# GpSimd multiplies the first 14 outputs by their gates and copies the second rows of the last two blocks; its queue is reordered

**Profiler page.** The page is one execution under the profiler, slowest core; times in us unless marked ns, Lnnn a source line. Parts: engine busy times, 40 slices in busy tenths (PEclk is TensorE's granted clock), DMA queues, the critical chain, the costliest instruction groups (busy, mean ns, idle before and its releaser), DMA issues. The chain is left out here.

```text
span 184.9 us, 5187 instructions
## 1 busy us (share of the span) xinstructions
PE 160.4 (87%) x1306; PEld 153.6 (83%) x1306; DVE 122.0 (66%) x569; ACT 94.4 (51%) x311; POOL 111.5 (60%) x168
## 2 busy tenths in 40 slices
PE   6999899999999999779999999999979999993000
PEld 6887889999999989678999898999979999992000
DVE  4612767868898999868998876844454555644073
ACT  3012863567767843875286646556446656560000
POOL 8872003526587798877858781787787775666000
PEclk9999999999999999999999999999999999999555
DMA  3999940699992139573757767967788784171594
GB/s 70 284 282 319 364 168 0 167 177 344 358 305 83 46 101 262 157 198 88 204 181 178 217 171 211 230 204 206 220 268 260 239 236 142 44 254 47 138 390 168
DMA packets 33949, 36.89 MB, mean 200 GB/s; under 512 B 4104, under 2 KB 23376, under 8 KB 33792
## 3 DMA queue, kind: packets, MB, share of 16 engines
q1 hardware_dynamic: 30528, 30.04, 57.6%
q0 software_dynamic: 2912, 6.44, 10.2%
q10 hardware_dynamic: 480, 0.08, 0.2%
HBM read 28.83 MB, written 7.71 MB: 198 GB/s over the span
## 5 line engine op out<-in xcount | busy, mean ns | idle before, releaser
L1201 ACT ACTIVATE hidden<-bank,b_c 128x128 f32<-128x128 f32 x156 | 44.3, 369 | 28.6 <-PE bank L1495 28.5
L603 POOL DMA_INDIRECT o_rows<-weighted,dest x39 | 37.6, 963 | 16.0 <-DVE weighted L961 8.6
L1495 PE MATMUL bank<-h_t,win_w 128*128 128x128 f32 x312 | 41.6, 277 | 0.4 <-DVE h_t L939 0.4
L1510 PE MATMUL bank<-w_sb,hidden 128*128 x312 | 41.4, 278 | 0.2 <-issue 0.2
L598 POOL DMA_INDIRECT pair_rows<-rows,slot x32 | 31.7, 992 | 14.5 <-issue 8.6
L1495 PEld LDWEIGHTS bank<-h_t,win_w 128*128 128x128 f32 x312 | 37.9, 192 | 0.7 <-DVE h_t L939 0.6
L1510 PEld LDWEIGHTS bank<-w_sb,hidden 128*128 128x128 f32 x312 | 37.8, 192 | 0.8 <-issue 0.6
L1141 ACT ACTIVATE hidden<-bank,bi_c 128x128 f32<-128x128 f32 x88 | 24.4, 375 | 11.6 <-PE bank L1398 11.6
L958 DVE TENSOR_TENSOR biased<-bank,b_all 128x128 f32<-128x128 f32 x39 | 11.3, 289 | 22.8 <-PE bank L1510 19.7
L1398 PE MATMUL bank<-x_t,win_w 128*128 (+1 forms) x176 | 23.0, 278 | 1.1 <-DVE x_t L735 0.7
L1416 PE MATMUL bank<-wo_sb,hidden 128*128 x176 | 23.2, 275 | 0.0
(11 more groups left out here) (227 smaller groups left out, 228.8 us busy)
## 6 DMA issues: line engine op xcount, KB each, us to landing
win_w<-in_L_cond_exp_w_dram SPq DMA_DIRECT2D x39, 256.0 KB, 3.2
win_w<-in_L_cond_Wi_dram SPq DMA_DIRECT2D x22, 256.0 KB, 7.4
pairs<-pair_rows SPq DMA_DIRECT2D x39, 65.0 KB
wo_sb<-in_L_cond_Wo_dram SPq DMA_DIRECT2D x8, 256.0 KB, 5.8
w_sb<-in_L_cond_exp_w_dram SPq DMA_DIRECT2D x8, 256.0 KB
o_all<-o_rows SPq DMA_DIRECT2D x4, 512.0 KB, 5.5
y_rows<-y SPq DMA_DIRECT2D x11, 128.0 KB
o_all<-in_x_dram SPq DMA_DIRECT2D x4, 256.0 KB, 5.0
```

Source lines behind the costliest of these rows:

```text
L603: pool.indirect_dma_start(o_rows, bass.IndirectOffsetOnAxis(dest[:, w:w + 1], 0), weighted[:, w % OUTS, :], None).then_inc(o_stored[w % OU ...
L1201: A.activation(hidden[:, w % 3, ft * P:(ft + 1) * P], bank[w % 2][:, ft * P:(ft + 1) * P], ACT.Relu, bias=b1_flat[:, bass.ds(bias, FT)][:, ...
L1495: last = mm(bank[w % 2][:, ft * P:(ft + 1) * P], win_w[:, (NW + w) % RING, ft * P:(ft + 1) * P], h_t[:, w % 3, :], start=True, stop=True)
L1510: last = mm(bank[3 + w % 2][:, 0:D], hidden[:, w % 3, ft * P:(ft + 1) * P], w2_sb[:, bass.ds(expert, FF)][:, ft * D:(ft + 1) * D], start=( ...
```

**Starting point.**

| what | value |
|---|---|
| median of 3 runs | 187.75 us (186.26 to 189.57) |
| profiled execution: its own time, and its span | 186.69 us, 184.9 us |
| PE, VectorE (DVE), ScalarE (ACT), GpSimd (POOL) busy | 87%, 66%, 51%, 60% |
| GpSimd: 39 stores of outputs, 32 scatters of pairs | 37.6 us (963 ns each), 31.7 us (992 ns each) |
| VectorE: 39 bias additions, 39 multiplies | 11.3 us (289 ns), 12.5 us (321 ns) |
| chain that ended last: last store from issue to landing, then the load of the rows | 2.22 us, 4.19 us |

**Reference program.**

```python
def layer0(x, idx, Wi, bi, Wo, bo, gamma, beta):         # x: 64 samples x 32 tokens x 128, one of 8 experts per sample
    h = gelu(einsum('bsh,bhi->bsi', x, Wi[idx]) + bi[idx][:, None])
    r = einsum('bsi,bih->bsh', h, Wo[idx]) + bo[idx][:, None] + x
    return layernorm(r) * gamma[idx][:, None] + beta[idx][:, None]

def layer1(x, subject_ids, ...):                         # mixture of 8 experts, two of them per token
    h = time_norm(layernorm(x) * ln_g + ln_b)            # second norm: over the 32 tokens of a sample
    h_flat = (h * gamma_s + beta_s).reshape(-1, 128)     # gamma_s, beta_s from a small network of the subject
    gates, idx = top_k(softmax(h_flat @ router_w), 2)
    gates = gates / gates.sum(-1, keepdims=True)
    hid = relu(einsum('nd,edf->nef', h_flat, exp_w1) + exp_b1)
    eout = einsum('nef,efd->ned', hid, exp_w2) + exp_b2
    return x + (the two chosen rows of eout, each times its gate, summed)
```

**Patch.** GpSimd gets the gate multiply of windows 0 to 13 in front of each of these stores; VectorE keeps it for windows 14 to 38. The bias sum has four buffers instead of two, and VectorE waits for GpSimd's multiply of window w-4 before it adds the bias of w. TensorE's second product waits for the bias addition instead of the multiply. In blocks 3 and 4, ScalarE copies a token's row once, and GpSimd makes the second copy just before the scatter that sends it. GpSimd's list is reordered from block 3's scatters to store 14.

```diff
+    BY_POOL = 14
+    COPIED = 3
...
-        biased = sb("biased", [P, 2, D])
+        biased = sb("biased", [P, 4, D])
...
+        def weighted(w):
+            return (s["weighted_pool"], w + 1) if w < BY_POOL else (s["weighted_ready"], w - BY_POOL + 1)
...
             # load_pairs(w), SyncE
                 if w >= 8:
-                    sp.wait_ge(s["weighted_ready"], w - 7)
+                    sp.wait_ge(*weighted(w - 8))
...
             # scatter(b, first, last), GpSimd
+                    if b >= COPIED and k:
+                        own.link(G_.tensor_copy(rows[:, TILE_AT[b] + t, k, 0:D], rows[:, TILE_AT[b] + t, 0, 0:D]))
                     pool.indirect_dma_start(pair_rows, bass.IndirectOffsetOnAxis(slot[:, at:at + 1], 0),
                                             rows[:, TILE_AT[b] + t, k, :], None).then_inc(scattered[b], 16)
 
             def store_out(w):
-                pool.wait_ge(s["weighted_ready"], w + 1)
+                if w < BY_POOL:
+                    pool.wait_ge(s["biased_ready"], w + 1)
+                    if w >= OUTS:
+                        pool.wait_ge(o_stored[w % OUTS], 16 * (w // OUTS))
+                    G_.tensor_scalar(outs[:, w % OUTS, :], biased[:, w % 4, :], pairs[:, w % 8, D + 1:D + 2], None, ALU.mult)\
+                        .then_inc(s["weighted_pool"], 1)
+                pool.wait_ge(*weighted(w))
                 pool.indirect_dma_start(o_rows, bass.IndirectOffsetOnAxis(dest[:, w:w + 1], 0),
-                                        weighted[:, w % OUTS, :], None).then_inc(o_stored[w % OUTS], 16)
+                                        outs[:, w % OUTS, :], None).then_inc(o_stored[w % OUTS], 16)
...
             scatter(3, 0, 2)
             root2(10)
-            scatter(3, 2, 8)
+            scatter(3, 2, 4)
+            store_out(1)
+            scatter(3, 4, 6)
+            store_out(2)
+            scatter(3, 6, 8)
+            store_out(3)
+            store_out(4)
             root_time(4)
-            store_out(1)
-            store_out(2)
-            scatter(4, 0, 1)
-            store_out(3)
-            scatter(4, 1, 4)
-            for w in range(4, 33):
+            for w in range(5, 11):
+                store_out(w)
+            for i in range(4):
+                scatter(4, i, i + 1)
+                store_out(11 + i)
+            for w in range(15, 33):
                 store_out(w)
             gather_y()
...
             # weigh(w), VectorE
+                own.join()
+                if w >= 4:
+                    dve.wait_ge(*weighted(min(w - 4, BY_POOL - 1)))
                 dve.wait_ge(s["down2_done"], w + 1)
-                own.link(V.tensor_tensor(biased[:, w % 2, :], bank[3 + w % 2][:, 0:D], b2_all[:, bass.ds(bias, D)], ALU.add))
-                if w >= OUTS:
+                V.tensor_tensor(biased[:, w % 4, :], bank[3 + w % 2][:, 0:D], b2_all[:, bass.ds(bias, D)], ALU.add)\
+                    .then_inc(s["biased_ready"], 1)
+                if w >= BY_POOL:
+                    dve.wait_ge(s["biased_ready"], w + 1)
                     dve.wait_ge(o_stored[w % OUTS], 16 * (w // OUTS))
-                V.tensor_scalar(weighted[:, w % OUTS, :], biased[:, w % 2, :], pairs[:, w % 8, D + 1:D + 2], None, ALU.mult)\
-                    .then_inc(s["weighted_ready"], 1)
+                    V.tensor_scalar(outs[:, w % OUTS, :], biased[:, w % 4, :], pairs[:, w % 8, D + 1:D + 2], None, ALU.mult)\
+                        .then_inc(s["weighted_ready"], 1)
...
             # copy_rows(b), ScalarE
+                k = 1 if b >= COPIED else K
-                A.copy(rows[:, at + n - 1, :, 0:D], bank[7][:, E:E + D].unsqueeze(1).to_broadcast([P, K, D]))\
+                A.copy(rows[:, at + n - 1, 0:k, 0:D], bank[7][:, E:E + D].unsqueeze(1).to_broadcast([P, k, D]))\
...
             # down2(w), TensorE
                 if w >= 2:
-                    pe.wait_ge(s["weighted_ready"], w - 1)
+                    pe.wait_ge(s["biased_ready"], w - 1)
```

More of the change, by code:

```diff
@@ L274, in build @@
         OUTS = 12
-        weighted = sb("weighted", [P, OUTS, D])
+        outs = sb("outs", [P, OUTS, D])
         y_all = sb("y_all", [P, TPP * D])
@@ L286, in build @@
             win2_ready win2_mm win2_out
-            pairs_turned h_t_ready relu_done down2_done weighted_ready y_all_landed summed out_stored"""
+            pairs_turned h_t_ready relu_done down2_done biased_ready weighted_pool weighted_ready y_all_landed summed out_stored"""
         s = {name: sem(name) for name in names.split()}
@@ L1171, in copy_rows @@
                 act.wait_ge(s["lead_ready"], b + 1)
-                A.copy(rows[:, at + n - 1, :, 0:D], bank[7][:, E:E + D].unsqueeze(1).to_broadcast([P, K, D]))\
+                k = 1 if b >= COPIED else K
+                A.copy(rows[:, at + n - 1, 0:k, 0:D], bank[7][:, E:E + D].unsqueeze(1).to_broadcast([P, k, D]))\
                     .then_inc(s["tile3_copied"], 1)
-                A.copy(rows[:, at:at + n - 1, :, 0:D], bank[6][:, 0:(n - 1) * (E + D)]
-                       .rearrange("p (t c) -> p t c", t=n - 1)[:, :, E:].unsqueeze(2).to_broadcast([P, n - 1, K, D]))\
+                A.copy(rows[:, at:at + n - 1, 0:k, 0:D], bank[6][:, 0:(n - 1) * (E + D)]
+                       .rearrange("p (t c) -> p t c", t=n - 1)[:, :, E:].unsqueeze(2).to_broadcast([P, n - 1, k, D]))\
                     .then_inc(s["rows_copied"], 1)
```

**Outcome.** The kernel now needs 9.5% more time.

The changed kernel took 203.64 us (median of 10, 202.07 to 208.74) against 186.08 us of the kernel before (median of 10, 183.93 to 189.57): the ratio is 1.0955, with a 95% interval of 1.0887 to 1.1023. It is 17.6 us slower by the medians.

The account below looks back on a forecast made before the run. The prediction took TensorE to bound the second layer, with GpSimd the other full queue; of two overlapping delays (about 5 and 9 us) the larger stays: 187.75 + 9 = 196.8 us, range 190.5 to 202.5.

Parts of the forecast that it names:

- the price of a store on GpSimd: GpSimd's stores 4 to 13 ahead of block 4's last scatter: about 1.6 us each, 10 x 1.6 in all.
- an addition: Scatter near 135 us, 2.2 us to land, about 2 to load window 21: turned near 138 instead of 128.72.
- what is lost behind a late window: After window 21 on TensorE: the 9 us delay stays unchanged to the end, with nothing added; stores catch up.
- TensorE is the limit and has no slack to give back: Second layer after 115 us: TensorE runs without gaps at 1.9 us a window, so any delay moves the end.
- the delays by the root and by the scatters overlap, and the larger stays: Block 4: about 5 us by root and loads, 9 us by the last scatter; only 9 us counts.
- the smaller delay: Block 4's root starts near 113 instead of 106.84 us, loads of windows 10 to 12 wait; TensorE loses about 5 us.
- a multiply on GpSimd: Each of 14 multiplies on GpSimd takes 0.3 us plus little waiting, estimated from a 128x128 iota of 0.34 us.
- The rival that the prediction named, 189.5 us,: Multiplies and copies fit GpSimd's 0.30 us gaps, TensorE runs ahead before 105 us, window 21 only 2 us late; within 2%: 0.10.

**Why the prediction was wrong.**

It said slower, and the kernel is slower by the way it named; but it gave 9 us (196.8 us, at most 202.5), and 17.6 us were measured (203.64). What failed are sizes in its sum: the price of a store on GpSimd, an addition, and what is lost behind a late window, which it put at nothing.

**The main cause.** GpSimd's one list became the limit up to block 4's last scatter. That scatter, which windows 21 to 38 need, stood behind ten more stores, and each of the 14 stores from 0 to 13 had become 0.70 us longer: it started at 139.83 us instead of 120.08. TensorE, which before turned (transposed) window 21 at 128.72 us, turned it at 144.13. With the order put back and GpSimd still doing all multiplies and copies (and with larger buffers, which that order needs), the kernel took 188.84 us against 187.00 of the kernel before (ratio 1.0217); with the order alone changed it took 197.96 us (ratio 1.0684). So the order is the larger part, and the multiplies enlarge what the order makes TensorE wait for.

**The step that held: TensorE is the limit and has no slack to give back.** The prediction read this from TensorE's gapless 1.9 us a window. The 15.4 us by which window 21 was late were all still there at the last store, which was 20.4 us late in the profiled execution.

**The step that held: the delays by the root and by the scatters overlap, and the larger stays.** The root is a step of the norm that block 4's routing waits for; four stores had been put ahead of it. With buffers so large that no load waits for a multiply, the changed kernel took 202.96 us; with the root moved early as well, 204.76; with the scatters moved early instead, 194.52. The root's own delay is a hidden one: with the scatters early the ratio to the kernel before is 1.0415, with both in the old order 1.0217, so the late root is worth some 4 us (0.02 of 186), which show only when the scatters no longer hold window 21. The prediction took the smaller delay, by the late root and by loads that wait for GpSimd's multiplies, for about 5 us, and that was too little: TensorE was 10.6 us late at window 20, before it waited for the scatter, and with the scatters early window 21 was still turned 58.7 us after window 0, against 61.7 with them late and 46.4 in the kernel before. The sum didn't show this, since it kept only the larger.

**The term that was mis-sized: a multiply on GpSimd.** The prediction took 0.3 us, from an iota of the same 128x128 shape (0.34 us), and 1.6 us a store. The multiply took 0.62 us, against 0.29 on VectorE, and another 0.28 us passed until GpSimd's transfer saw the result; a store took 1.96 us. Fourteen times 0.36 us is 5.0 us, about what the last scatter missed the forecast by (near 135, measured 139.83). The iota stood in well for the copy only, which took 0.30 us. The Trainium skill says, in "GPSIMD Engine Reference", section "4.1 Engine selection", that elementwise work is about twice as slow on GpSimd where it has two inputs, and roughly line-rate where it has one: the trace agrees for the copy (0.30 against 0.29 us of a VectorE copy), and for the multiply by one value a partition it shows 2.2 times (617 against 286 ns, the medians), the rate of the two-input case.

**The addition.** From the scatter near 135 us, with 2.2 us to land and about 2 to load, the prediction wrote 138 for window 21. Its own terms give 139.2, and a sum near 198 us. The two terms were right: from the scatter's start to the turning 4.3 us were measured. Of the 6.1 us by which window 21 came later than forecast, 4.8 are the scatter's and 1.2 this slip.

**The term that was left out: what is lost behind a late window.** The prediction carried the delay of window 21 unchanged to the end. In the trace another 5.0 us were lost after it, and 3.4 in that of the kernel with larger buffers. In the first, 4.7 of the 5.0 us lie where TensorE waited for the loads of windows 22, 25 and 29: SyncE's list is in order too, and the load of window 22 stood behind the held one and two loads of weights; why those of 25 and 29 came late isn't shown. The forecast delay of window 21 (9.3), what it missed (6.1) and these 5.0 make the 20.4 us of the profiled execution; the medians differ by 17.6, and what made that execution longer isn't shown. TensorE also ran at a granted clock of 0.50 for a while after each of its two waits of over 4 us, 11 products in 2 us instead of 21. The Trainium skill ("TensorE: Matmul & The Clock Gate", "Part 1: The HAM clock gate") holds that the clock is throttled by default and released by activity, with which these stretches agree. Behind window 21 that clock cost nothing that shows: windows 21 and 22 were turned 4.34 us apart with it, and 4.64 us apart at full clock with the order alone changed, since window 22 waited for its load either way.

**The rival that the prediction named, 189.5 us,** needed multiplies that fit into the 0.30 us between two transfers. They took 0.90 us with the wait for their result, in place of that 0.30.

**What to carry to other kernels.**

An engine that issues transfers is one ordered list: before work is put on it, find the one item that the critical engine needs soonest, and count everything that now stands ahead of it, at a price measured for that operation on that engine. Moving work to an engine at 60% busy says little, since here the changed list was all but without a pause for 50 us (92 to 142). Where two delays overlap, size both: taking away the larger gives back only the difference, here 3.0 us at window 21, and what was lost behind it. And where one held load has many later ones behind it in an ordered list, add what is lost there. TensorE's low clock after a wait counts only where no later wait covers it: it cost nothing behind window 21 here, but with the scatters moved early TensorE did 43 products from 115 to 125 us at a granted clock of 0.51, against 91 in the ten us after that, and waited for no load afterwards.

**What the runs showed of the hardware that wasn't expected.**

- GpSimd's 128x128 multiply by a column took 612 to 658 ns over 14 of them, its copy of the same shape 302 ns in the mean, and 0.28 us passed between the end of either and the transfer that waited for it.
- An order that only puts ready work first can make work late elsewhere: with the order alone changed, GpSimd stood 3.74 us waiting for an output that was late because of GpSimd's own late root, with ready scatters behind it.
- A lower TensorE clock can stand in the place of a wait: windows 21 and 22 were turned 4.34 us apart with the granted clock at 0.67 to 0.50 and a wait of 0.90 us, and 4.64 us apart at a clock of 1.00 and a wait of 2.51 us.
